# Filler products in the first heads' gaps, and later layers reordered with their norms clipped over a pair of columns

**Profiler page.** The page is one execution under the profiler, slowest core; times in us unless marked ns, Lnnn a source line. Parts: engine busy times, 40 slices in busy tenths (PEclk is TensorE's granted clock), DMA queues, the critical chain, the costliest instruction groups (busy, mean ns, idle before and its releaser), DMA issues. The chain is left out here.

```text
span 501.2 us, 8184 instructions; the slowest of 8 cores (496.2 to 501.5 us)
## 1 busy us (share of the span) xinstructions
PE 436.5 (87%) x2722; PEld 316.8 (63%) x2722; DVE 363.4 (73%) x712; ACT 279.2 (56%) x580; POOL 298.7 (60%) x270
## 2 busy tenths in 40 slices
PE   1784699989999999999999999999988768898796
PEld 1543578757676777766776767766765424774385
DVE  6674865788788778677778778678512399949975
ACT  2555114654674755665755745655534347887864
POOL 1320111977888888887877888889877482003211
PEclk9986555999999999999999999999999697999999
DMA  7930000000000000051000000000000120001100
GB/s 190 208 96 2 1 0 2 1 2 2 0 2 1 1 2 18 4 172 55 6 6 1 6 6 2 7 5 1 7 5 2 53 52 1 1 2 25 30 1 16
DMA packets 14251, 12.44 MB, mean 25 GB/s; under 512 B 4758, under 2 KB 11936, under 8 KB 14148
## 3 DMA queue, kind: packets, MB, share of 16 engines
q1 hardware_dynamic: 13012, 11.35, 9.1%
q10 hardware_dynamic: 1200, 0.59, 0.5%
HBM read 10.38 MB, written 0.20 MB: 21 GB/s over the span
## 5 line engine op out<-in xcount | busy, mean ns | idle before, releaser
L838 POOL TENSOR_TENSOR psum<-psum,pr 128x712 f32<-128x712 f32 (+1 forms) x96 | 142.2, 1481 | 12.1 <-ACT pr L765 1.7
L872 DVE TENSOR_REDUCE mneg<-ps 128x1 f32<-128x768 f32 (+2 forms) x96 | 103.0, 1086 | 38.0 <-PE ps L593 37.9
L765 ACT ACTIVATE pr<-ps 128x712 f32<-128x712 f32 (+2 forms) x128 | 88.9, 695 | 63.5 <-PE ps L611 61.3
L819 POOL TENSOR_TENSOR kLw<-kx,kHw 96x1024 fp32r<-96x1024 f32 x16 | 38.5, 2408 | 29.9 <-ACT kHw L751 22.2
L609 PE MATMUL ps<-qL,kH 96*128 96x356 f32 (+1 forms) x128 | 48.7, 381 | 2.1 <-ACT mT L756 1.0
L627 PE MATMUL ps<-pr,cN 128*32 128x356 f32 (+2 forms) x256 | 48.1, 440 | 0.0
L627 PE MATMUL ps<-pr,V 128*32 128x356 f32 (+2 forms) x256 | 48.1, 440 | 0.0
L609 PEld LDWEIGHTS ps<-qL,kH 96*128 96x128 f32 x128 | 24.4, 191 | 31.2 <-issue 26.1
L733 ACT ACTIVATE kx<-ps 32x1024 f32<-32x1024 f32 x16 | 16.3, 1017 | 45.4 <-PE ps L582 45.4
L611 PE MATMUL ps<-qH,kHw 98*128 98x356 f32 (+1 forms) x128 | 40.9, 319 | 0.0
L609 PE MATMUL ps<-qL,kHw 96*128 96x356 f32 (+1 forms) x128 | 40.7, 318 | 0.0
(11 more groups left out here) (285 smaller groups left out, 1140.8 us busy)
## 6 DMA issues: line engine op xcount, KB each, us to landing
wqkv<-in_w_qkv SPq DMA_DIRECT2D x1, 1536.0 KB
f_vO<-f_vN SPq DMA_DIRECT2D x10, 128.0 KB, 2.3
wk<-in_w_wink SPq DMA_DIRECT2D x1, 768.0 KB, 10.0
wselk<-in_w_selk SPq DMA_DIRECT2D x1, 768.0 KB, 6.0
w<-in_w SPq DMA_DIRECT2D x1, 682.0 KB
wq<-in_w_q SPq DMA_DIRECT2D x1, 576.0 KB, 12.0
x<-in_x SPq DMA_DIRECT2D x2, 256.0 KB, 6.1
x<-in_x ACTq DMA_DIRECT2D x2, 256.0 KB, 7.9
```

Of the source, the lines that this page charges most:

```text
L765: act.activation(pr[(KT * u + i) % NPR][:, :, lo:], pair(k)[:, :, lo:NQ], ACT.Exp).then_inc(free[k], 1)
L819: pool.tensor_tensor(kLw[u % KEYS_AHEAD][:], kx[0:QK, :], kHw[u % KEYS_AHEAD][0:QK, :].bitcast(F32), ALU.subtract).then_inc(S("kLw_done"), 1)
L838: pool.tensor_tensor(psum[u % 2][:, :, lo:], psum[u % 2][:, :, lo:], tile[:, :, lo:], ALU.add).then_inc(S("summed"), 1)
L872: dve.tensor_reduce(mneg[:, QT * a + j:QT * a + j + 1], pair(k)[:, :, 0:w], AX.XY, ALU.max, negate=True).then_inc(free[k], 1)
```

**Starting point.**

| | before |
|---|---|
| time, median of 3 (lowest, highest) | 505.35 us (505.14, 506.15) |
| the profiled execution: time | 503.91 us |
| the profiled execution: span of the slowest core | 501.5 us (cores: 496.2 to 501.5) |
| TensorE busy | 436.5 us (87%), 2722 products |
| VectorE busy | 363.4 us (73%) |
| ScalarE busy | 279.2 us (56%) |
| GpSimd busy | 298.7 us (60%) |
| mean granted TensorE clock, slowest core | 0.935 |

**Computes.**

```python
# attention: 16 heads, three branches (compressed keys, 32 selected tokens, direct keys), mixed by a gate
q = concat([nq @ w_dq_nope, rope(nq @ w_dq_rope)])
scores = (x @ w_imp)[..., 0]
_, idx = jax.lax.top_k(scores, 32)
a1, a2, a3 = attn(q, k1, v1), attn(q, ks[idx], vs[idx]), attn(q, kw, vw)
x = x + (g[:, 0] * a1 + g[:, 1] * a2 + g[:, 2] * a3) @ w_proj
...
# later layers, twice
def l2norm(t):
    return t / jnp.clip(jnp.linalg.norm(t, axis=-1, keepdims=True), 1e-12)
q, k = rotary_xpos(l2norm(q) * qs, l2norm(k) * ksc)
x = x + local_attention(q, k, v) @ wo      # 8 heads of 64, window 64
h = layernorm(shift_token(x)) * lg + lb
a, g = split(h @ w1 + b1)
x = x + (a * gelu(g)) @ w2 + b2
```

**Change tried.** Two parts. (1) TensorE computes products that nobody reads: 8 at the end of `prepare` and 50 at six places of `RAMP`, each 128 rows by 512 columns, into a PSUM bank that is not in use at that time. (2) `LAYERS` has the same steps in another order, and in `nq` and `nk` the sum goes to the first column of a pair whose second column holds 1e-24 (set once by GpSimd), and the clip is a maximum reduction over the pair instead of an operation with a constant. The values are the same.

```diff
--- before.py
+++ after.py
@@ -384,6 +384,9 @@
             mm.then_inc(S("abs_full"), 1)
             for t in range(EARLY, KT):
                 values(t)
+            pe.wait_ge(S("yTh"), 2)
+            for _ in range(PREP_FILLERS):
+                pe.matmul(ps[:, 4, :], K["yTh"][:, 0:P], K["yTh"][:, 0:BANK], start=True, stop=True)
 
 
 
@@ -396,6 +399,7 @@
 KEYS_AHEAD = 2
 SELECTED = [3, 7, 9, 15]
 AFTER = 6
+PREP_FILLERS = 8
 
 
 
@@ -412,9 +416,9 @@
 
 
 RAMP = [
-    ("qr 0",), ("q 0", 1), ("ynT 0", 2), ("imp 0", 1), ("top 0 0",), ("top 0 1",), ("top 0 2",), ("ql 0",), ("wvo 0", 0), ("k 0", 0), ("top 0 3",),
+    ("qr 0",), ("q 0", 1), ("ynT 0", 2), ("filler 0 6",), ("imp 0", 1), ("top 0 0",), ("top 0 1",), ("top 0 2",), ("ql 0",), ("wvo 0", 0), ("filler 1 16",), ("k 0", 0), ("top 0 3",),
     ("cand 0",), ("pick 0 0",), ("pick 0 1",), ("pick 0 2",), ("pick 0 3",), ("need 0",), ("qh 0",), ("back 0",), ("kept 0 0",), ("kept 0 1",),
-    ("kept 0 2",), ("kept 0 3",), ("mx 0 0 0", 1), ("keep 0", 2), ("kr 0",), ("kh 0",), ("rank 0", 1), ("mx 0 0 1", 2), ("mx 0 0 2", 0),
+    ("kept 0 2",), ("kept 0 3",), ("filler 2 9",), ("mx 0 0 0", 1), ("filler 3 8",), ("keep 0", 2), ("kr 0",), ("kh 0",), ("filler 4 3",), ("rank 0", 1), ("mx 0 0 1", 2), ("filler 5 8",), ("mx 0 0 2", 0),
     ("sel 0", 1), ("mx 0 1 1", 2), ("selv 0", 0), ("mx 0 1 0", 1), ("mx 0 1 2", 0), ("q 1", 2), ("mt 0", 0), ("qh 1",), ("k 1", 0), ("selk 0", 1),
     ("kl 0",), ("qr 1",), ("kh 1",), ("ql 1",), ("kr 1",), ("mx 1 0 0", 2), ("S 0 0", 1), ("kl 1",), ("S 0 1", 0), ("mx 1 0 2", 2), ("S 0 2", 1),
     ("mx 1 1 2", 0), ("S 0 3", 2), ("qr 2",), ("q 2", 1), ("S 0 4", 0), ("mx 1 1 0", 2), ("mx 1 0 1", 0), ("ql 2",), ("qh 2",), ("W 0 0",),
@@ -571,7 +575,11 @@
                     k, n = PLACE[step]
                     wait_past(pe, free[k], n)
                     A = pair(k)
-                if op == "q":
+                if op == "filler":
+
+                    for _ in range(step[2]):
+                        pe.matmul(ps[:, OUT, :], K["wkh"][:, 0:P], K["yTh"][:, 0:BANK], start=True, stop=True)
+                elif op == "q":
                     pe.matmul(A[:, 0, 0:NQ], wq[:, u, :], K["nqT"][:], start=True, stop=True).then_inc(full[k], 1)
                 elif op == "k":
                     w = slice(QK * u, QK * u + P)
@@ -1028,15 +1036,15 @@
 
 
 LAYERS = """
-rq.0.0 T.0.0 T.0.1 aq.0.0 rk.0.1 ak.0.1 av.0.1 ak.0.0 T.0.2 ao.0.1 av.0.0 nk.0.1 av.0.2 nk.0.0 rk.0.0 aq.0.1 ak.0.2 nq.0.0 aq.0.2 tq.0.0
-tk.0.0 rq.0.1 tk.0.1 tq.0.1 kn.0.0 ao.0.0 kn.0.1 rq.0.2 nq.0.1 rk.0.2 nk.0.2 s0.0.0 kn.0.2 tq.0.2 s1.0.0 s0.0.1 w0.0.0 e0.0.0 tk.0.2 e1.0.0
-nq.0.2 s1.0.1 p0.0.0 e1.0.1 w1.0.0 s1.0.2 p1.0.0 w1.0.1 e0.0.1 o0.0.0 o1.0.0 w0.0.1 e1.0.2 s0.0.2 p1.0.1 c.0.0 w1.0.2 e0.0.2 p0.0.1 o1.0.1
-sh.0.0 rs.0.0 p1.0.2 w0.0.2 ln.0.0 o0.0.1 ao.0.2 o1.0.2 p0.0.2 mt.0.0 c.0.1 g.0.0 o0.0.2 a.0.0 sh.0.1 c.0.2 ln.0.1 rs.0.1 out.0.0 sh.0.2
-mt.0.1 ao.1.0 T.1.0 rs.0.2 g.0.1 ln.0.2 a.0.1 mt.0.2 aq.1.0 ak.1.0 rq.1.0 g.0.2 out.0.1 a.0.2 T.1.1 nk.1.0 rk.1.0 out.0.2 ak.1.1 av.1.1
-T.1.2 nq.1.0 rk.1.1 aq.1.1 nk.1.1 tq.1.0 aq.1.2 av.1.0 kn.1.0 nq.1.1 kn.1.1 tk.1.0 rq.1.1 rq.1.2 ak.1.2 tk.1.1 nk.1.2 s0.1.0 tq.1.1 e0.1.0
-tq.1.2 rk.1.2 nq.1.2 s1.1.1 kn.1.2 w0.1.0 av.1.2 s1.1.0 e1.1.1 tk.1.2 s0.1.1 w1.1.1 e1.1.0 p0.1.0 s1.1.2 w1.1.0 e0.1.1 e1.1.2 e0.1.2 p1.1.1
-s0.1.2 p1.1.0 w0.1.1 o0.1.0 o1.1.0 w1.1.2 w0.1.2 p0.1.1 o1.1.1 p1.1.2 c.1.0 p0.1.2 o1.1.2 ao.1.1 o0.1.1 o0.1.2 ao.1.2 sh.1.0 c.1.1 rs.1.0
-c.1.2 rs.1.1 ln.1.0 sh.1.1 sh.1.2 mt.1.0 ln.1.1 rs.1.2 mt.1.1 g.1.0 ln.1.2 mt.1.2 a.1.0 g.1.1 a.1.1 g.1.2 a.1.2 out.1.0 out.1.1 out.1.2
+rk.0.0 T.0.0 T.0.1 T.0.2 av.0.0 aq.0.0 ak.0.0 av.0.1 aq.0.2 rq.0.0 aq.0.1 ak.0.1 ak.0.2 nk.0.0 nq.0.0 rk.0.1 nk.0.1 rq.0.1 av.0.2 tk.0.0
+tq.0.0 tq.0.1 rq.0.2 kn.0.0 nk.0.2 ao.0.2 nq.0.1 kn.0.1 ao.0.1 rk.0.2 s0.0.0 kn.0.2 tk.0.1 s1.0.0 w0.0.0 ao.0.0 e0.0.0 s1.0.1 tq.0.2 tk.0.2
+e1.0.0 e1.0.1 s0.0.1 p0.0.0 nq.0.2 w1.0.0 s1.0.2 p1.0.0 w1.0.1 e0.0.1 o0.0.0 o1.0.0 w0.0.1 s0.0.2 p1.0.1 c.0.0 e1.0.2 w1.0.2 e0.0.2 p0.0.1
+o1.0.1 sh.0.0 p1.0.2 w0.0.2 rs.0.0 o0.0.1 ln.0.0 o1.0.2 mt.0.0 p0.0.2 c.0.1 g.0.0 o0.0.2 sh.0.1 rs.0.1 a.0.0 c.0.2 ln.0.1 out.0.0 mt.0.1
+sh.0.2 T.1.0 rs.0.2 ln.0.2 g.0.1 a.0.1 mt.0.2 ao.1.0 aq.1.0 rq.1.0 ak.1.0 g.0.2 out.0.1 nq.1.0 a.0.2 T.1.1 rk.1.0 av.1.0 out.0.2 ak.1.1
+nk.1.0 T.1.2 rk.1.1 av.1.1 aq.1.1 av.1.2 nk.1.1 nq.1.1 tq.1.0 kn.1.0 aq.1.2 tk.1.0 kn.1.1 tk.1.1 rq.1.1 rq.1.2 s0.1.0 ak.1.2 tq.1.1 tq.1.2
+nk.1.2 rk.1.2 e0.1.0 e1.1.1 s1.1.1 kn.1.2 w0.1.0 nq.1.2 s1.1.0 tk.1.2 s0.1.1 e1.1.0 w1.1.1 s1.1.2 p0.1.0 e0.1.1 w1.1.0 e1.1.2 s0.1.2 e0.1.2
+p1.1.1 p1.1.0 w1.1.2 w0.1.1 o0.1.0 o1.1.0 w0.1.2 o1.1.1 p0.1.1 p1.1.2 c.1.0 p0.1.2 o0.1.1 o1.1.2 o0.1.2 sh.1.0 c.1.1 ln.1.0 rs.1.0 c.1.2
+sh.1.1 mt.1.0 rs.1.1 sh.1.2 ln.1.1 ln.1.2 a.1.0 rs.1.2 mt.1.1 mt.1.2 g.1.0 ao.1.2 ao.1.1 g.1.1 a.1.1 g.1.2 a.1.2 out.1.0 out.1.1 out.1.2
 """
 FFN_STEPS = [(op, int(l), int(t)) for op, l, t in (step.split(".") for step in LAYERS.split())]
 BANKS = 8
@@ -1066,6 +1074,7 @@
         vO = [tiles(f"vO{l}", [P, INNER]) for l in range(DEPTH)]
         sq, turned, sines = ([tiles(f"{n}{i}", [P, INNER]) for i in range(2)] for n in ("sq", "turned", "sines"))
         ss, ln_ss, rn = ([tiles(f"{n}{i}", [P, FH]) for i in range(2)] for n in ("ss", "ln_ss", "rn"))
+        floored = [tiles(f"floored{i}", [P, FH, 2]) for i in range(2)]
         qT = tiles("qT", [P, FH // 2, P])
         sm = tiles("sm", [P, FH, P])
         mx, ng, rs, rr = (tiles(n, [P, FH]) for n in ("mx", "ng", "rs", "rr"))
@@ -1305,6 +1314,8 @@
                     pool.tensor_tensor(tabs[:, l, n], raw[:, n], gains[:, l, n:n + 1, :].to_broadcast([P, QT, FD]), ALU.mult).then_inc(S("tables"), 1)
 
 
+            for tile in floored[0] + floored[1]:
+                pool.memset(tile[:, :, 1], 1.0e-24).then_inc(S("floors"), 1)
             for l in range(DEPTH):
                 pool.memset(hT[l][:, 0:1], 0.0).then_inc(S("zeroed"), 1)
             for l in range(DEPTH):
@@ -1373,9 +1384,12 @@
                 elif op in ("nq", "nk"):
                     i = QK_OF[op[1]]
                     wait_nth(dve, f"squares_{op[1]}", "a" + op[1], l, t)
-                    dve.tensor_reduce(ss[i][t][:], heads(sq[i][t][:]), AX.X, ALU.add).then_inc(S(f"sums_{op[1]}"), 1)
+                    if l:
+                        dve.wait_ge(S(f"clipped_{op[1]}"), NTH[op, l - 1, t] + 1)
+                    dve.tensor_reduce(floored[i][t][:, :, 0], heads(sq[i][t][:]), AX.X, ALU.add).then_inc(S(f"sums_{op[1]}"), 1)
                     dve.wait_ge(S(f"sums_{op[1]}"), NTH[step] + 1)
-                    dve.tensor_scalar(ss[i][t][:], ss[i][t][:], 1e-24, None, ALU.max).then_inc(S(f"clipped_{op[1]}"), 1)
+                    dve.wait_ge(S("floors"), 2 * QT)
+                    dve.tensor_reduce(ss[i][t][:], floored[i][t][:], AX.X, ALU.max).then_inc(S(f"clipped_{op[1]}"), 1)
                 elif op == "kn":
                     wait_nth(dve, "norm_k", "nk", l, t)
                     wait_nth(dve, "turned_k", "rk", l, t)
```

**Outcome.** Faster: a run takes 0.57% less time than it did.

| | before | after |
|---|---|---|
| time, median of 21 runs each | 505.91 us | 503.09 us |
| ratio after to before, 95% interval | | 0.9943 (0.9927 to 0.996) |
| the profiled execution: time | 503.91 us | 505.3 us |
| the profiled execution: span of the slowest core | 501.5 us | 503.6 us (cores: 495.2 to 503.6) |
| TensorE busy | 436.5 us, 2722 products | 444.7 us, 2780 products |

A forecast was written before the change was run, and what follows sets the result against it. TensorE at half speed was taken to bound the first heads and VectorE the later layers; 505.35 - 7 (fillers) - 6.5 (clip and order) = 491.85, about 492 us, range 486 to 500.

The forecast's parts named there:

- the new order I take as worth 0.5 us: Later layers, from 391 us to the end: the reordered list of steps was taken to save 0.5 us.
- The clip, forecast at 6 us net of GpSimd's sums: Later layers: clip no longer held up by GpSimd; 4 us from the long one, 3 from others, 1 given back.
- The long one gives 4 us: Later layers: the clip that took 4.36 us, ending at 410.22, was to fall to about 0.2 us.
- The slower case of the prediction: Clock falls despite fillers, some 10 us outlast gaps, clip's time moves to waiting for GpSimd's sums: 512 us; slower, chance 0.04.
- The fillers, forecast at 7 us: First heads, 36 to 88 us: unread products in TensorE's gaps keep its clock up, saving 7 us net.
- if the clock holds: First heads: condition for 23 us of dense TensorE work, 64 to 87 us, to shrink towards 11.5 us.
- the two stretches: First heads, 36 to 88 us, and later layers, from 391 us; between them the change was to do nothing.

**Why the prediction was wrong.**

The kernel went from 505.91 to 503.09 us (ratio 0.9943, 0.9927 to 0.996). The forecast was 492 us, between 486 and 500: the direction held, the size did not, and the time lies outside the range. By the stage times the new order was off by 6.3 us, the clip and the fillers by 2.8 us each; the direction held only because two gains that were smaller than forecast still outweighed the loss.

**Main cause of the outcome.** Two gains of together 7.4 us (4.2 and 3.2) stood against a loss of about 5.8 us that was not foreseen: the new order of the later layers. With the fillers and the new clip but the old order, the later layers took 106.1 us (from the copy of the attention's result to the end, median of eight cores), with the new order 111.9; with the old clip it was 109.3 against 114.1. The kernel with the old order and all the rest took 496.68 us (ratio to before 0.9832, 0.978 to 0.9883). Putting only the first 67 of the 180 steps back gave 107.4 us and a time of 497.11, so 4.5 of the 5.8 us lie in the start of the first layer; the rest is within the spread over the cores.

**The step that failed: "the new order I take as worth 0.5 us".** No row stood behind it. The list could have been read against the rows of before: it puts the rotation of the first tile's keys first on VectorE while their projection is TensorE's third, and projections end about 1.7 us apart there, so VectorE starts 10.1 us into the stage instead of 7.4. That late start was my first explanation, and alone it is not enough: with the key projection moved to the front VectorE started at 7.7 us and nothing was gained (112.3 us), since GpSimd's sums began no sooner and the scaling of the keys then stood 5.06 us for them. The traces show two differences at the start. GpSimd zeroes buffers and builds tables for the second layer before its first sum, which comes 14.5 us into the stage; in the new order it then has five sums ready and runs them in one row of 6.15 us, with VectorE's scaling of the keys standing until it ends, so that one scaling is done at 21.2 us where the old order has two at 20.8 us. And the new order sends VectorE to scores, norms and softmax before their inputs are ready: 4.1 us of waits in the changed kernel against 0.5 us with the old start. How the 4.5 us divide between the two was not measured apart. Moving GpSimd's preparation for the second layer behind the sums brought the new order's later layers to 108.7 us, 3.2 us less; but the old order has the same preparation (first sum at 14.8 us) and was not run without it, so this is a remedy that was measured, and how much of the order's loss it explains stays open.

**The clip, forecast at 6 us net of GpSimd's sums.** The mechanism was right: the new clip took 0.17 us each of twelve times, where the old one took 0.17 to 4.36, and each old clip of 0.50 us or more ended within 0.05 us of the end of an instruction of GpSimd. The size was off: with the old order it brought 3.2 us (109.3 to 106.1), with the new one 2.2 us (114.1 to 111.9). "The long one gives 4 us", with 1 us given back, was the term that was too large. In the old order VectorE, freed of the clip, waited 3.92 us for the very sums, nearly the 4.19 us by which the long clip had been held up; in the new order the scaling of the keys, which reads two SBUF operands, stood for GpSimd in its place. The slower case of the prediction named this very move.

**The fillers, forecast at 7 us.** Right in mechanism, mis-sized: 4.2 us (first heads 47.3 to 43.1 us). The forecast let 23 us of dense work from 64 to 87 us shrink towards 11.5 "if the clock holds", and it held only to about 65 us. From there to about 86 us TensorE was at 1.2 GHz again on the slowest core of the profile, though busy 4.48 of the 5 us before the fall and never idle for more than 0.54 us at a time from 52 to 65 us. So the gain came almost whole ahead of that work. As the median of the cores, the product that gathers the selected tokens came 25.5 us after the attention's first product, instead of 27.0, and the product behind it, which projects them to values, 27.9 instead of 31.4 us: 3.5 us. From there to the first score product it took 15.3 us instead of 15.9. What a clock that holds is worth is seen on one core of the kernel with the key projection ahead, whose attention is the same: at 1.00 and 0.91 from 65 to 75 us that last stretch took 10.4 us, and the first heads 38.9 us, 8.4 us less than before. That is one core of one execution; why the clock held on it is not shown, and whether more fillers behind 65 us would hold it on all was not tried.

**What was right.** Nothing changed between the two stretches (307.6 and 307.9 us), and the fillers cost nothing later: alone, they left the later layers at 109.3 us.

**What to carry to other kernels.**

A change made of parts is forecast part by part, and a part without a row behind it is open in sign: a reordered list deserves a reading of which engine starts when and which product it waits for. When an instruction is freed from a wait on another engine, look at the next one that needs that engine, or its ports: here the queue of GpSimd was the thing to shorten (3.2 us for moving its preparation for a later layer, in the new order), not only the instruction that stood for it. And when a part of a bundle gives less than it should, undo each part alone: the two fastest kernels here are the change without its new order and the one with the old start of it, 496.68 and 497.11 us.

**What the runs showed of the hardware.**

A VectorE instruction that contends with GpSimd can stand for a whole row of GpSimd's instructions, not only for the one under way. The scaling of the keys (128 x 512, both operands in SBUF, 0.69 us when free) took 5.06 us in the kernel with the key projection ahead, over the ends of three sums of 1.23 us (6.13 / 5) in which it found no place, and went through only when the row was over. In the kernel with the second layer's tables later it ran in 0.72 us between two sums, and the second sum took 1.69 us instead of 1.27. The rotations, which read one operand from PSUM, ran beside the same sums in 0.68 to 0.69 us, and the reductions in 0.67 to 0.68 us. The Trainium skill, in "SBUF — State Buffer", section "Who interferes with whom", states that a VectorE instruction with two SBUF inputs contends with a GpSimd instruction that reads SBUF, that an operation with a constant can enter a mode that takes both ports and so contend, that a reduction never contends on this chip, and that the one that comes second blocks for the whole of the other's instruction. The kinds of instructions agree with the traces here; for the length the measurement decides, and with the sums it is the row, not the first of them.

It is not so for every row. In the kernel before, GpSimd built tables in a row of four instructions, and a clip that started 0.12 us into the row ended after 0.50 us, with the first of the four (0.59 us long):

```profile
403.36 2.25 POOL L1305 TENSOR_TENSOR f_tabs<-f_raw,f_gains 128x192 f32<-128x192 f32 x4
...
403.48 0.50 DVE L1378 TENSOR_SCALAR f_ss<-f_ss 128x8 f32<-128x8 f32 x1
```

What lets an instruction in at one such end and not at another is not shown.

The granted clock can fall in a stretch in which TensorE is mostly busy: on the slowest core after, it was 1.00 in every window from 45 us to 65 us, TensorE was busy 4.48 us of the last 5 us of these, and the next window had 0.57. And it need not be the same on the cores of one execution: in the kernel with the key projection ahead the stretch from the value projection of the selected tokens to the first score product, the same work on each core, took 10.4 to 15.9 us.
